# Attention beside a mixture of experts: one softmax from S with transposed probability blocks, and gate and up weights in quarters

## What was changed

The stacks, the second product S transposed, the rows with the maxima, the product with ones and GpSimd's masking go. q and k are rotated, transposed once per tile of 128 tokens (four transposes each) and copied by ScalarE. S comes from float32 operands of 32 rows, each head in its own 32 partitions and its own bank of the ring; a group fills all four banks three times (512 columns; 384 and 128; 256). VectorE takes maxima as before, with the scale and sign folded in; ScalarE takes the exponentials straight from S, row by row, with the maximum as bias, and the sums as accumulator. The probabilities are transposed in ten blocks of four heads per group through two banks, six blocks copied by ScalarE and four by VectorE. The reciprocal is of 128x16, widened by GpSimd, transposed and copied. Gate and up weights are waited for, released and loaded in four quarters of the contraction, each as two transfers for both experts. The output tile shares the memory of the probabilities, the input tile gets its own.

```diff
+        ring = ctx.enter_context(nc.psum_tensor("ring", [P, 4, 512], F32))
+        o_bank, pt = bank("o_bank"), bank("pt")
...
+        FILLS = ((3,), (2, 0), (1,))
+        POFF = (896, 1024, 512, 0)
+        SOFTMAX_N = NT * GH
+        BLOCKS = ((0, 3), (1, 3), (2, 3), (3, 3), (0, 2), (1, 2), (2, 2), (0, 0), (0, 1), (1, 1))
+        BY_DVE = ((2, 3), (3, 3), (1, 2), (0, 0))
+        BY_ACT = tuple(b for b in BLOCKS if b not in BY_DVE)
+        IN_EA = ((1, 3), (3, 3))
...
             def gate_up(i, g):
-                sp.wait_ge(gu_full, START + PAIRS * i + g)
-                for ab in range(2):
+                n = PAIRS * i + g
+                for k in range(KC):
+                    if type(n) is not int or n:
+                        sp.wait_ge(gu_full, START + KC * (n - 1) + k + 1)
                     for w in range(2):
-                        sp.dma_start(wgu[:, w, ab], gv[w][bass.ds(i * 2 * PAIRS + (2 * g + ab), 1)]
-                                     .rearrange("e p k i -> p (e k) i")).then_inc(gu_in, 16)
+                        sp.dma_start(wgu[:, w, :, k], gv[w][bass.ds(2 * n, 2), :, k].rearrange("e p i -> p e i"))\
+                            .then_inc(gu_in[k], 16)
...
+                def exps(g, fill, heads):
+                    for h in heads:
+                        act.wait_ge(s_read, START + len(FILLS) * GH * (NG * i + g) + GH * fill + h + 1)
+                        for t, col, width in fill_blocks(fill):
+                            nc.scalar.activation(prob[:, h, POFF[t]:POFF[t] + width], ring[:, h, col:col + width], ACT.Exp,
+                                                 scale=-1.0, bias=bias[:, t, h:h + 1],
+                                                 accum_out=total[:, t, h:h + 1]).then_inc(exp_done, 1)
+                def block_out(g, kt, qt):
+                    act.wait_ge(block_full, START + len(BLOCKS) * (NG * i + g) + BLOCKS.index((kt, qt)) + 1)
+                    nc.scalar.activation(block_of(probT, kt, qt), block_bank(kt, qt), ACT.Copy).then_inc(block_by_act, 1)
...
+                def peaks(g, fill):
+                    dve.wait_ge(*full(i, "s", g, fill, GH - 1))
...
                     for h in range(GH):
+                        for t, col, width in fill_blocks(fill):
+                            part = ring[:, h, col:col + width]
                             last = nc.vector.tensor_tensor_reduce(
+                                out=part, in0=part, in1=mask[:, S - width:S], scale=-SCALE, scalar=3e38,
+                                op0=ALU.add, op1=ALU.min, accum_out=bias[:, t, h:h + 1])
                         last.then_inc(s_read, 1)
...
+                def block_out(g, kt, qt):
+                    dve.wait_ge(block_full, START + len(BLOCKS) * (NG * i + g) + BLOCKS.index((kt, qt)) + 1)
+                    nc.vector.tensor_copy(block_of(probT, kt, qt), block_bank(kt, qt)).then_inc(block_by_dve, 1)
+                def inverse(g):
+                    dve.wait_ge(exp_done, START + SOFTMAX_N * (NG * i + g + 1))
+                    nc.vector.reciprocal(inv[:], total[:]).then_inc(inv_ready, 1)
...
+                    if g:
+                        inverse(g - 1)
+                    peaks(g, 0)
+                    if g:
                         expert_out(g)
-                    dve.wait_ge(*full(i, "shift", g))
-                    for h in (2, 3):
-                        nc.vector.tensor_copy(stacks[0][SPLIT:SHIFT, h], bank_of("shift", g)[HD * h:HD * h + 2, :])\
-                            .then_inc(shift_in[1], 1)
+                    peaks(g, 1)
+                    block_out(g, 2, 3)
+                    block_out(g, 3, 3)
+                    peaks(g, 2)
                     if g:
-                        heads_out(g - 1)
-                    if g < NG - 1:
-                        split(g + 1)
+                        heads_scaled(g - 1)
+                    block_out(g, 1, 2)
+                    if g:
+                        heads_low(g - 1)
+                    block_out(g, 0, 0)
...
+                def turn(n):
+                    t, j = TILES[n]
+                    b = acquire("turn", n)
+                    pe.wait_ge(qk_ready, START + 2 * NT * i + n + 1)
+                    for g in range(NG):
+                        last = nc.tensor.transpose(b[:, g * P:(g + 1) * P], qk[:, n % 2, g * P:(g + 1) * P], ident[:])
+                    last.then_inc(ring_full, 1)
...
+                def scores(g, fill):
+                    for s, value in quad_released(i, "s", g, fill):
+                        pe.wait_ge(s, value)
+                    banks = [bank_of("s", g, fill, h) for h in range(GH)]
+                    if g == 0 and fill == 0:
+                        pe.wait_ge(turn_ready, START + 2 * NT * (i + 1))
+                    for t, col, width in fill_blocks(fill):
+                        for h, b in enumerate(banks):
+                            d = slice(HD * h, HD * (h + 1))
+                            last = nc.tensor.matmul(b[:, col:col + width], turned[d, 0, g, t * P:(t + 1) * P],
+                                                    turned[d, 1, g, 0:width], start=True, stop=True)
+                    last.then_inc(ring_full, 1)
...
+                def block(g, kt, qt):
+                    n = BLOCKS.index((kt, qt))
+                    fill = [qt in f for f in FILLS].index(True)
+                    pe.wait_ge(exp_done, START + SOFTMAX_N * (NG * i + g) + exps_through(fill))
+                    if (kt, qt) not in IN_EA:
...
-                    b = acquire("shift", g)
+                        last = nc.tensor.transpose(b[:, h], prob[:, h, POFF[qt] + kt * P:POFF[qt] + (kt + 1) * P], ident[:])
+                    last.then_inc(block_full, 1)
...
                 for g in range(NG):
+                    next_pair = g + 1 < PAIRS or more
                     scores(g, 0)
                     if g:
-                        sums(g - 1)
+                        block(g - 1, 0, 1)
+                        expert_turn(i, g)
+                        block(g - 1, 1, 1)
+                        expert_down(g)
+                        inverses(g - 1)
                     else:
-                        project(1, 2)
+                        project_v(2)
+                        project_v(3, range(2))
                     scores(g, 1)
                     if g:
                         values(g - 1)
                     else:
-                        project(2, 2)
+                        project_v(3, range(2, KC))
+                    block(g, 0, 3)
+                    block(g, 1, 3)
+                    block(g, 2, 3)
+                    block(g, 3, 3)
+                    if next_pair:
+                        pe.wait_ge(*copied(i, g, (3, 3)))
+                        expert_rows(i, g + 1)
                     scores(g, 2)
-                    if g:
-                        expert_down(g)
-                    else:
-                        project(3, 2)
-                    if is_first(i) and g == 0:
-                        expert_rows(0, 0)
-                        expert_gate_up(0, 0)
-                        expert_turn(0, 0)
-                        expert_down(0)
-                    next_pair = g + 1 < PAIRS or more
-                    shifts(g)
-                    if next_pair:
-                        expert_rows(i, g + 1)
-                    scores_t(g, 0)
-                    if next_pair:
-                        expert_gate_up(i, g + 1)
-                    scores_t(g, 1)
-                    if g < NG - 1:
-                        stack(g + 1)
-                    if next_pair and g < NG - 1:
-                        expert_turn(i, g + 1)
+                    for k, (kt, qt) in enumerate(((0, 2), (1, 2), (2, 2), (0, 0))):
+                        if next_pair:
+                            expert_gate_up(i, g + 1, range(k, k + 1))
+                        block(g, kt, qt)
```

More of the change, by code:

```diff
@@ L666, in stage_two @@
         now_set, added = count("now_set"), sem("added")
[L670 to L680, removed]
@@ new lines, in stage_two, with fill_blocks, exps_through @@
+        POFF = (896, 1024, 512, 0)
[4 more added lines that the diff above has]
+        IN_EA = ((1, 3), (3, 3))
+        def fill_blocks(fill):
+            col = 0
+            for t in FILLS[fill]:
+                yield t, col, P * (t + 1)
+                col += P * (t + 1)
+        def exps_through(fill):
+            return GH * sum(len(f) for f in FILLS[:fill + 1])
@@ new lines, in copied, with v_use, qk_use @@
+        def copied(i, g, block):
+            if block in BY_DVE:
+                return block_by_dve, START + len(BY_DVE) * (NG * i + g) + BY_DVE.index(block) + 1
+            return block_by_act, START + len(BY_ACT) * (NG * i + g) + BY_ACT.index(block) + 1
+        TILES = [(t, j) for j in range(2) for t in range(NT)]
+        PAD = ((), None, 0)
+        def v_use(t):
+            return [(("v", t), v_ready, t + 1)]
+        def qk_use(n):
```

(186 more changed lines are left out.)

284 lines of the change are left out of this document (80 added, 204 removed).

## The computation

```
q, k, v = proj(Wq), proj(Wk), proj(Wv)          # 16 heads of 32
q = q * cos + rotate_half(q) * sin              # k likewise
scores = einsum('bhqd,bhkd->bhqk', q, k) / sqrt(32), causal
out = einsum('bhqk,bhkd->bhqd', softmax(scores), v); attention = out @ Wo.T
# 64 experts, top 4 of the router, at most 64 tokens of each expert per sequence list:
y = (silu(x_ec @ w_gate) * (x_ec @ w_up)) @ w_down   # 512 -> 384 -> 512
combined = scatter_add(y * w_ec) + shared expert of the same shape
```

## Where the time went without the edit

| what | value |
|---|---|
| median of 3 runs | 1506.64 us |
| profiled execution: its time | 1501.36 us |
| profiled execution: its span | 1499.7 us |
| PE (TensorE matmul) busy | 1415.6 us (94%) |
| DVE (VectorE) busy | 1011.1 us (67%) |
| POOL (GpSimd) busy | 514.7 us (34%) |
| ACT (ScalarE) busy | 488.3 us (33%) |
| granted TensorE clock, mean | 0.992 |
| 746 to 892 us, one sequence of stage two: PE / DVE / ACT busy | 142.66 / 98.90 / 51.09 us |
| chain that ended last, whole span: PE / issue | 55% / 17% |

### Its profile

One profiled execution on the slowest core, in us unless ns is written; L12 is line 12 of the kernel. 1 busy time (PEld: TensorE's weight loads), 2 busy tenths in 40 slices (PEclk: granted clock), 3 DMA queues, 4 the chain that ended last, 5 costly groups with the idle time before them and its releaser, 6 DMA issues.

```text
span 1499.7 us, 26201 instructions
## 1 busy us (share of the span) xinstructions
PE 1415.6 (94%) x8808; PEld 976.9 (65%) x8808; DVE 1011.1 (67%) x2722; ACT 488.3 (33%) x905; POOL 514.7 (34%) x1000
## 2 busy tenths in 40 slices
PE   6999999698999999999999999999999999999995
PEld 5878888574557655766575657565756675567553
DVE  4888887564857685668566846674768476847682
ACT  2222212013531453144314431443154315331532
POOL 0365465512521252135213421342143214321421
PEclk9999999899999999999999999999999999999998
DMA  5242431517763375337534752475247514761532
GB/s 191 85 141 98 142 125 58 193 14 229 235 213 75 120 232 195 78 132 229 182 77 144 236 171 69 144 249 165 62 145 255 168 53 158 243 176 42 183 99 35
DMA packets 140092, 219.15 MB, mean 146 GB/s; under 512 B 19152, under 2 KB 86224, under 8 KB 139936
## 3 DMA queue, kind: packets, MB, share of 16 engines
q1 hardware_dynamic: 123824, 191.75, 37.0%
q0 software_dynamic: 16144, 25.74, 9.4%
HBM read 183.77 MB, written 33.98 MB: 145 GB/s over the span
## 4 chain that ended last, share of the span: by engine, by line
PE 55%; issue 17%; DVE 3%; ACT 2%; POOL 2%; DMA 1%; DVEq 0%; POOLq 0%; ACTq 0%
PE ring L1157 8%; PE ea L1134 6%; PE ring L57 6%; PE ring L1237 6%; PE ring L1172 5%; PE eb L1134 5%; PE sum_bank L1202 5%; PE ring L1186 5%; PE o_bank L1202 5%; PE eb L1222 5%; DVE stack_q L1104 2%; DMA out_rows<-ye,now_s 1%; ACT stack_q L972 1%; PE ea L1142 1%; ACT prob L945 1%
## 5 line engine op out<-in xcount | busy, mean ns | idle before, releaser
L810 POOL TENSOR_TENSOR pool_idle<-pool_zero 128x1 f32<-128x1 f32 x296 | 68.1, 230 | 794.0 <-PE ea L1124 351.8
L1035 DVE CUSTOM_DVE_ANT_0 ring<-ring,mask 128x512 f32<-128x512 f32 (+3 forms) x512 | 234.4, 519 | 55.3 <-issue 55.3
L945 ACT ACTIVATE prob<-ring 128x512 f32<-128x512 f32 x320 | 163.4, 614 | 0.1
L57 PE MATMUL ring<-w_h,xo_h 128*128 128x512 f32 x384 | 154.8, 403 | 2.8 <-DVE xo_l L1058 1.4
L57 PE MATMUL ring<-w_h,xo_l 128*128 128x512 f32 x384 | 151.7, 395 | 0.0
L57 PE MATMUL ring<-w_l,xo_h 128*128 128x512 f32 x384 | 151.4, 394 | 0.0
L77 POOL DMA_INDIRECT slots<-entry,row_u x128 | 135.1, 1055 | 37.3 <-issue 37.3
L1042 DVE RECIPROCAL t<-sum_bank 128x512 f32<-128x512 f32 x32 | 107.4, 3358 | 59.2 <-PE sum_bank L1202 58.4
L1186 PE MATMUL ring<-stack_q,stack_k 98*128 98x512 f32 (+3 forms) x512 | 118.3, 350 | 19.6 <-ACT stack_q L972 10.1
L1157 PE MATMUL ring<-ident,parts 128*96 128x128 f32 x1024 | 123.6, 274 | 8.8 <-POOL parts L857 7.1
L1186 PEld LDWEIGHTS ring<-stack_q,stack_k 98*128 98x128 f32 x512 | 82.1, 188 | 68.9 <-issue 23.5
(11 more groups left out here) (157 smaller groups left out, 2613.3 us busy)
## 6 DMA issues: line engine op xcount, KB each, us to landing
wgu<-in_w_gate SPq DMA_DIRECT2D x64, 768.0 KB, 6.6
wgu<-in_w_up SPq DMA_DIRECT2D x64, 768.0 KB, 8.7
wdn<-in_w_down SPq DMA_DIRECT2D x64, 768.0 KB, 6.1
x_in<-in_x SPq DMA_DIRECT2D x8, 1024.0 KB, 6.0
xn_rows<-xn SPq DMA_DIRECT2D x8, 1024.0 KB, 4.5
out_rows<-y_out SPq DMA_DIRECT2D x32, 256.0 KB, 2.0
qk<-xn_rows SPq DMA_DIRECT2D x8, 1024.0 KB, 12.2
out_rows<-wo_out POOLq DMA_DIRECT2D x8, 1024.0 KB, 9.7
```

Source lines behind the costliest of these rows:

```text
L57: last = nc.tensor.matmul(out, left(a, c), right(b, c), start=(m == 0), stop=(m == len(terms) - 1))
L945: nc.scalar.activation(to, scores, ACT.Exp, scale=SCALE).then_inc(exp_done, 1)
L1035: last = nc.vector.tensor_tensor_reduce(out=part, in0=part, in1=mask[:, S - width:S], scale=1.0, scalar=-3e38, op0=ALU.add, op1=ALU.max, a ...
```

## Timing with the edit

Change in run time: +3.9%.

The change is slower: the ratio to the kernel before is 1.0386, 95% interval 1.0359 to 1.0412 (before 1506.36 us median).

A forecast was written before the change was run, and what follows sets the result against it. TensorE sets the pace in stage two, busy 142.66 of 146 us per sequence. 15 us less work less 10 to 12 us of new waits leave about 4 us per sequence, 32 us in all: 1475 us, range 1405 to 1555 us.

The forecast's parts named there:

- 9.4 us leave TensorE per group: Stage two: stack transposes (3.87 us), S transposed (about 3.3 us) and the sums (2.29 us) go, 9.4 us together.
- 4.8 us of block transposes: Stage two, TensorE per group: 40 block transposes come, at 0.121 us each about 4.8 us.
- the sum: TensorE's work per sequence: four groups and the q and k transposes, 38 - 19 - 4 = 15 us less.
- waits of 2 to 3 us per group: Stage two: TensorE newly waits 2 to 3 us per group, since the next fill of S needs four heads' maxima and exponentials.
- 15 us less work per sequence: TensorE, four groups and the added transposes: 15 us less per sequence, 120 us over eight, if TensorE stayed full.
- 10 to 12 us of new waits: Stage two, per sequence: TensorE's new waits of 2 to 3 us per group, 10 to 12 us together.
- leave 4 us: Per sequence: about 4 us of saving remain after the new waits, 32 us in all.
- The way to the other side: Group loop of maxima, exponentials and block copies takes 26 us, not 24.85; with added transposes some 1560 us; slower 0.35.
- the loads in quarters only keep out of the way: Gate and up weights: loading in quarters only keeps the loads out of the way; no gain was given.

## Looking back

### Why the prediction was wrong: the group stayed as long as it was, and a new wait and the clock came on top

The main cause of the loss, 58 us by the ratio: one group of four heads takes 24.48 us at full clock after the change and took 24.85 us before, so that the work taken off TensorE buys 0.37 us per group, 12 us in 32 groups. Against this stand three costs, of which runs separate the first two:

- **A wait at the start of each sequence but the first, about 20 us.** VectorE's scaling of an expert's result, moved ahead of the rotations of q and k, waits for the store of the previous sequence (6.21 us idle), and TensorE stood empty for 2.65 us behind it. With that one call put back behind the rotations the kernel took 1540.46 us instead of about 1563 us.
- **The clock, about 20 us.** The mean granted clock was 0.966 to 0.968, against 0.984 to 0.992 of the kernel before. With useless products put into TensorE's waits the clock was 0.987 to 0.990 and the kernel took 1542.21 us, though TensorE had more to do. With the call put back and the useless products in, the kernel took 1519.81 us.
- **The transposes of q and k.** 32 per sequence, 0.44 us for four, 3.5 us per sequence, 28 us in all; less the 12 us of the groups this leaves 16 us, which is about the 15 us by which the kernel with both edits is slower than before (ratio 1.0100). From one sequence to the next, in the middle of the run, that kernel takes 150.9 to 151.4 us and the kernel before 148.2 to 148.6. The sum is worked out from the trace and not isolated by a run; it leaves out what else changed at the start of a sequence and in its first group.

Point by point:

1. *That 9.4 us leave TensorE per group and 4.8 us of block transposes come.* What leaves was nearly right: S transposed took 2.86 us, not 3.3, so that it was 9.0 us. What comes was not. The four transposes of a block take 0.58 to 0.66 us between other products, about 6 us for ten blocks, not 4.8, which was sized by the back-to-back stacks at 0.121 us each; the quarters of gate and up between them take 1.45 us each, 5.8 us where they took 5.35 us in one piece (0.80 us and seven times 0.65); the transposes of the reciprocals, 0.6 us, were not in the sum. In return the transposes of the maxima left too, 0.5 us, and S, for which the sum booked no gain, fell from 3.7 to 2.8 us, though not to 2.3. The work per group is 21.4 us (24.48 less 3.1 us of waits), not about 20.
2. *That waits of 2 to 3 us per group give most of it back, because all four banks wait for maxima and exponentials.* The size was nearly right, 3.1 us, the reason only in part. The waits are 0.18, 0.86, 0.25, 0.74, 0.97 and 0.12 us. With the sums left out the group took 24.22 us, with the maxima left out 23.82 us: each alone is worth 0.26 and 0.66 us. Over half, 0.25 + 0.74 + 0.97 us, is TensorE waiting for the copy of a block, in the two banks through which all blocks go; the 0.97 us stayed to the hundredth in both runs, the 0.74 us fell to 0.56 in both. The Trainium skill says of a transpose on TensorE that its output goes to PSUM "so you need a DVE copy after" (TensorE: Matmul & The Clock Gate, Part 4); the trace agrees that a copy follows, by ScalarE or by VectorE, with 0.49 to 0.70 us on the chain at three places of the group. Another bank for the blocks was not tried.
3. *That 15 us less work per sequence, less 10 to 12 us of new waits, leave 4 us, hence 1475 us.* This is the step that failed, and first of all in the length of a group. By the prediction's own terms, 24.85 - 9.4 + 4.8 us and 2.5 us of waits, a group should have come to about 22.8 us, 2.1 us less than before. It measured 24.48 us, 0.37 us less: over 1 us more work than the sum had, and 0.6 us more waits. Of the 88 us between 1475 us and about 1563 us, 45 are still there when the misplaced call is put back and the waits are filled (1519.81 us); the 1.7 us per group, 55 us in 32 groups by the trace, cover them roughly. The other 43 us are two terms that the sum put at nothing: it took the sequence as four groups and the added transposes, and looked neither at what else was moved at its start (the scaling ahead of the rotations, legible in the new kernel) nor at what waits do to the clock.
4. *The way to the other side: a loop of 26 us per group, 1560 us.* The time came out near it by luck: the loop was 24.48 us, and the loss came by other ways.
5. *That the loads in quarters only keep out of the way.* Loaded whole, the kernel took 1570.07 us (ratio 1.0421, interval 1.0378 to 1.0465, overlapping the change's 1.0359 to 1.0412). They are not the cause, as forecast.

Of the clock in the kernel after (stretch in us from the start, length, busy time and instructions of PE, PEld, DVE, ACT, POOL, granted clock, DMA share, GB/s), around the first group of a sequence:

```profile
988.00:991.00 3.00, 1.05 (x9) 0.76 (x8) 1.96 (x12) 2.19 (x10) 0.00 (x0) 0.99 0.00 0
991.00:994.00 3.00, 2.72 (x12) 1.62 (x9) 0.69 (x1) 2.84 (x10) 0.00 (x0) 0.50 0.00 0
...
997.00:1000.00 3.00, 3.00 (x12) 0.77 (x8) 1.63 (x9) 1.93 (x8) 1.04 (x1) 0.50 0.30 91
1000.00:1003.00 3.00, 3.00 (x18) 1.65 (x16) 0.00 (x0) 0.60 (x1) 0.00 (x0) 0.80 0.55 169
1003.00:1006.00 3.00, 3.00 (x20) 1.39 (x20) 0.69 (x1) 0.60 (x1) 0.00 (x0) 1.00 0.92 294
```

TensorE is busy 1.05 of 3 us at full clock, and right behind that the clock is granted at 0.50, the lower of its two levels (1.2 of 2.4 GHz), for about 10 us; it is at 1.00 again from 1003 us on, and TensorE had been busy without a break from 997 us on. The Trainium skill puts it so: "the default state is throttled, and activity releases the throttle" (TensorE: Matmul & The Clock Gate, Part 1, What's actually happening); the trace agrees, with 0.50 behind the wait and 1.00 from 1003 us on. In a run of the kernel with the scaling put back (1535.08 us) the clock falls in a middle group too, where no wait is longer than 0.97 us:

```profile
1007.00:1010.00 3.00, 1.56 (x11) 0.85 (x9) 1.27 (x4) 2.75 (x10) 0.00 (x0) 1.00 1.04 336
1010.00:1013.00 3.00, 2.48 (x16) 1.26 (x18) 1.17 (x7) 0.97 (x3) 1.34 (x4) 0.73 0.86 294
1013.00:1016.00 3.00, 3.00 (x14) 1.01 (x12) 1.28 (x5) 2.10 (x10) 1.87 (x3) 0.70 0.52 100
```

That group took 25.90 us (1003.86 to 1029.76), the one ahead of it, with the same waits and the clock at 1.00, 24.48 us. Whether the waits alone, or the transposes between them too, let the clock fall is not separated by the useless products, which stand beside both.

### What to carry to other kernels

Work taken off the busiest engine counts only as far as the loop around it gets shorter: list the waits that the new order creates, block by block, before the saving is booked. Where an in-order engine gets a call moved ahead in its program, look up what that call waits for, since everything behind it inherits the wait (here a store, about 20 us). And waits of TensorE under a microsecond are not free when they come close together: here they cost the clock in the products behind them in some groups (25.90 instead of 24.48 us), and with the longer waits at the start of a sequence the clock cost as much again as the misplaced call.

### What was not expected of the hardware

- Useless products made the kernel faster (1542.21 us against about 1563) and steadier: its four runs lie within 3.2 us, while the kernel with the scaling put back alone, whose waits were left empty, spread from 1534.54 us at clock 0.974 to 1555.27 us at 0.960.
- ScalarE's accumulator reads take 209 ns each in the rows, 16 in a group, and overlap their neighbours there, and yet leaving all of them out shortened the group by 0.26 us only.
- At five starts of a sequence TensorE waits some 2 us for nothing that the profile shows (9.9 us in all), and ScalarE at the same time; the kernel before has no such wait there. With the useless products this gap is gone, but 7.3 us of waiting for the split input stand in its place. Its cause stays open.
